# Reading the expert results back once the blocks that hold pairs are stored, through one room instead of three

## The diff under test

It has three parts. **One:** TensorE makes one more product beside the table (17 owners by 48 blocks, with a column that is 128 for a real expert and 0 for the seventeenth owner). VectorE sums from it, for each block pair `u`, the passes in which the pair's first block is owned by a real expert, and scales that to a count of the semaphore (`landed`, 32 per pass). SP loads the four counts into registers behind its last block load and waits for these instead of `32 * ITERS`. It still waits for all stores at its end. **Two:** both choices are read into `yrow`. All four groups' first choices are read first; a group's second choices are read into the same place once VectorE has added its first choices (`s_part`). **Three:** VectorE adds all first choices and then all second choices.

```diff
+            sp.wait_ge(s_landed, 1)
+            wanted = [sp.value_load(landed[0:1, u:u + 1], min_val=32, max_val=32 * ITERS)
+                      for u in range(PAIRS_IN_BODY)]
+            for u in range(PAIRS_IN_BODY):
+                sp.wait_ge(s_stored[u], wanted[u])
+            for k in range(TOPK):
+                for g in range(NG):
+                    if k == 1:
+                        sp.wait_ge(s_part, g + 1)
+                    ts = slice(g * GT, (g + 1) * GT)
+                    sp.dma_start(yrow[:, ts, 0:H], rs_v[:, k, ts, :]).then_inc(s_back[k][g], 16)
             for u in range(PAIRS_IN_BODY):
                 sp.wait_ge(s_stored[u], 32 * ITERS)
-            for g in range(NG):
-                ts = slice(g * GT, (g + 1) * GT)
-                sp.dma_start(yrow[:, ts, 0:H], rs_v[:, 0, ts, :]).then_inc(s_back[0][g], 16)
-                half, h0 = (yg[:, :, 0:H], g * GT) if g < NG // 2 else (res, g * GT - RING)
-                sp.dma_start(half[:, h0:h0 + GT, :], rs_v[:, 1, ts, :]).then_inc(s_back[1][g], 16)
...
-            nc.tensor.matmul(bank[5][0:1, 208:208 + NB], ecol[:, 2:3], owner[:, :],
+            nc.tensor.matmul(bank[5][0:1, 208:208 + NB], ecol[:, 2:3], owner[:, :], start=True, stop=True)
+            nc.tensor.matmul(bank[5][0:1, 272:272 + NB], ecol[:, 1:2], owner[:, :],
                              start=True, stop=True).then_inc(s_tab_ps, 1)
...
             dve.wait_ge(s_tab_ps, 1)
+            nc.vector.tensor_reduce(
+                filled[:, :], bank[5][0:1, 272:272 + NB].rearrange("p (i u s) -> p u i s", i=ITERS, s=2)[:, :, :, 0],
+                axis=AX.X, op=ALU.add)
             after(nc.vector.tensor_copy(table[0:1, 0, :], bank[5][0:1, 144:144 + NB]))
             nc.vector.tensor_copy(table[0:1, 1, :], bank[5][0:1, 208:208 + NB]).then_inc(s_table, 1)
+            nc.vector.tensor_scalar(landed[:, :], filled[:, :], 32.0 / P, None, ALU.mult).then_inc(s_landed, 1)
...
-            for g in range(NG):
-                for k in range(TOPK):
+            for k in range(TOPK):
+                for g in range(NG):
                     dve.wait_ge(s_back[k][g], 16)
+                    if k == 1:
+                        dve.wait_ge(s_part, g + 1)
                     for t in range(g * GT, (g + 1) * GT):
-                        r = second(t) if k else yrow[:, t, 0:H]
-                        last = nc.vector.scalar_tensor_tensor(x_sb[:, t, :], r, score[:, k, t:t + 1],
+                        last = nc.vector.scalar_tensor_tensor(x_sb[:, t, :], yrow[:, t, 0:H], score[:, k, t:t + 1],
                                                               x_sb[:, t, :], ALU.mult, ALU.add)
-                        if k == TOPK - 1:
+                        if k == 1:
                             last.then_inc(s_sum, 1)
                     if k == 0:
                         last.then_inc(s_part, 1)
-                        dve.wait_ge(s_part, g + 1)
```

More of the change, by code:

```diff
@@ L138, in adaln_moe_ffn @@
         table = sb("table", [1, 2, NB], I32)
+        filled = sb("filled", [1, PAIRS_IN_BODY])
+        landed = sb("landed", [1, PAIRS_IN_BODY], I32)
         yg = sb("yg", [P, RING, RW])
@@ L152, in adaln_moe_ffn @@
         yT = res[:, :, :].rearrange("p a b -> p (a b)").rearrange("p (b c s) -> p b c s", b=2, c=HC)
-        def second(t):
-            return yg[:, t, 0:H] if t < RING else res[:, t - RING, :]
         bank = [ctx.enter_context(nc.psum_tensor(f"bank{i}", [P, 512], FP32)) for i in range(8)]
@@ L211, in adaln_moe_ffn @@
         s_table = sem("s_table")
+        s_landed = sem("s_landed")
         s_yg = [sem(f"s_yg{u}") for u in range(PAIRS_IN_BODY)]
```

## The computation

```python
logits = x @ router_weight
topk_w, topk_i = jax.lax.top_k(logits, K)            # K = 2
topk_w = jax.nn.softmax(topk_w, axis=-1)
scores = jnp.einsum('tk,tke->te', topk_w, one_hot)
gu = jnp.einsum('th,ehf->tef', x, gate_up_proj) + gate_up_proj_bias
...
act = (up + 1.0) * glu
out = jnp.einsum('tei,eih,te->th', act, down_proj, scores)
out = out + jnp.einsum('te,eh->th', scores, down_proj_bias)
```

## Where the time went without the edit

| what | value |
|---|---|
| three runs | 188.4, 187.59, 185.32 us, median 187.59 |
| span of the profiled execution, first to last instruction | 185.1 us |
| its own whole time | not printed apart; the span lies 0.2 us under the fastest of the three runs |
| mean granted TensorE clock | 0.834 |
| busy: PE, DVE, ACT, POOL | 135.2, 115.6, 82.7, 90.6 us |
| last matmul ends, last store starts, first read back is issued | 156, 161.6, 163.8 us |

### One profiled run, no edit

The page is one execution under the profiler, slowest core; times in us unless marked ns, Lnnn a source line. Parts: engine busy times, 40 slices in busy tenths (PEclk is TensorE's granted clock), DMA queues, the critical chain, the costliest instruction groups (busy, mean ns, idle before and its releaser), DMA issues.

```text
span 185.1 us, 3421 instructions
## 1 busy us (share of the span) xinstructions
PE 135.2 (73%) x909; PEld 113.9 (62%) x910; DVE 115.6 (62%) x316; ACT 82.7 (45%) x172; POOL 90.6 (49%) x113
## 2 busy tenths in 40 slices
PE   6999999986193089999999999999999994000000
PEld 5749485836063056679899899899999983000000
DVE  0326878794893322244979878788788871006983
ACT  2224447474430942322566767676676764000000
POOL 6000487867878773000046675857667678710000
PEclk9999999998559755557999999999999999555555
DMA  4999723946829453610335365544665400029995
GB/s 129 281 343 348 224 84 76 344 145 197 311 80 268 168 178 134 170 58 4 103 102 162 117 206 148 158 147 144 197 184 185 145 30 28 0 63 359 355 384 200
DMA packets 30042, 32.21 MB, mean 174 GB/s; under 512 B 4954, under 2 KB 27982, under 8 KB 30032
## 3 DMA queue, kind: packets, MB, share of 16 engines
q1 hardware_dynamic: 24016, 21.57, 39.2%
q0 software_dynamic: 3840, 8.42, 13.0%
q10 hardware_dynamic: 2176, 2.10, 3.3%
HBM read 19.25 MB, written 14.84 MB: 184 GB/s over the span
## 4 chain that ended last, share of the span: by engine, by line
PE 66%; DVE 11%; issue 8%; DMA 7%; SPq 3%; POOL 2%; ACT 1%; POOLq 1%; DVEq 0%
PE bank L750 18%; PE bank L771 9%; PE bank L612 8%; PE bank L738 7%; DMA res<-pair_results 6%; PE bank L566 5%; PE bank L622 4%; PE bank L706 3%; PE bank L722 3%; PE bank L760 3%; PE bank L600 2%; SPq L365 2%; DVE topi L861 1%; POOL pair_results L448 1%; PE bank L587 1%
## 5 line engine op out<-in xcount | busy, mean ns | idle before, releaser
L448 POOL DMA_INDIRECT pair_results<-res,idx x48 | 48.2, 1004 | 43.3 <-ACT res L526 30.3
L420 POOL DMA_INDIRECT dispatched<-yrow,slot x32 | 36.5, 1141 | 26.3 <-DVE slot L881 17.4
L750 PE MATMUL bank<-wgu_hi,ygT_hi 128*128 x96 | 29.4, 306 | 0.0
L750 PE MATMUL bank<-wgu_raw,ygT_hi 128*128 x96 | 27.3, 284 | 0.0
L750 PE MATMUL bank<-wgu_hi,ygT_lo 128*128 x96 | 27.2, 283 | 0.0
L966 DVE TENSOR_TENSOR gub<-bank,gu_bias 128x256 f32<-128x256 f32 x48 | 18.1, 419 | 4.9 <-PE bank L750 4.6
L954 DVE TENSOR_TENSOR ygT_lo<-bank,ygT_hi 128x512 fp32r<-128x512 f32 x24 | 16.6, 691 | 7.0 <-ACT ygT_hi L509 5.9
L750 PEld LDWEIGHTS bank<-wgu_hi,ygT_hi 128*128 128x128 f32 x96 | 18.6, 194 | 0.3 <-issue 0.2
L750 PEld LDWEIGHTS bank<-wgu_raw,ygT_hi 128*128 128x128 f32 x96 | 18.7, 195 | 0.0
L750 PEld LDWEIGHTS bank<-wgu_hi,ygT_lo 128*128 128x128 f32 x96 | 18.6, 193 | 0.0
L771 PE MATMUL bank<-wd_hi,actT_hi 128*128 x48 | 15.6, 324 | 1.5 <-DVE actT_lo L959 1.5
(11 more groups left out here) (134 smaller groups left out, 262.8 us busy)
## 6 DMA issues: line engine op xcount, KB each, us to landing
yg<-dispatched SPq DMA_DIRECT2D x48, 128.5 KB, 2.5
wgu_raw<-in_L_ffn_gate_up_proj SPq DMA_DIRECT2D x8, 512.0 KB, 6.3
dispatched<-pad SPq DMA_DIRECT2D x4, 514.0 KB, 7.1
x_sb<-in_x SPq DMA_DIRECT2D x4, 512.0 KB, 4.9
wd_raw<-in_L_ffn_down_proj SPq DMA_DIRECT2D x8, 256.0 KB, 7.0
yrow<-pair_results SPq DMA_DIRECT2D x4, 512.0 KB, 7.2
out<-x_sb ACTq DMA_DIRECT2D x8, 256.0 KB, 5.0
yg<-pair_results SPq DMA_DIRECT2D x2, 512.0 KB, 6.2
```

The costliest lines, as they stand in the source:

```text
L420: nc.gpsimd.indirect_dma_start(out=xs, out_offset=bass.IndirectOffsetOnAxis(ap=slot[:, t, k:k + 1], axis=0), in_=yrow[:, t, :], in_offset= ...
L448: nc.gpsimd.indirect_dma_start(out=rs, out_offset=bass.IndirectOffsetOnAxis(ap=idx[:, s:s + 1], axis=0), in_=res[:, s, :], in_offset=None, ...
L750: last = nc.tensor.matmul(o, ygT[yp][:, u % 2, j, c, :], wgu[wp][:, bass.ds(e * (HC * F2) + c * F2, F2)], start=(c == 0 and n == 0), stop= ...
```

## A guess before measuring

The tail bounds the kernel, not TensorE: first read at 156.06, adds to 173.6, last write to 176.2, plus 0.3 for DMA gives span 176.5, 8.6 less than 185.1; median 187.59 becomes 179.0, range 175.7 to 181.8.

## On the chip

Faster: a run takes 3.3% less time than it did.

The changed kernel took 181.06 us at the median of four runs (179.85 to 183.3), the kernel before 188.0 beside it (185.32 to 189.53). The ratio is 0.967, with an interval of 0.962 to 0.973: faster by about 6.1 us. I had forecast 8.6. That 181.06 lies inside my range of 175.7 to 181.8 is no credit to the sum: the range reached so far only because it took in the late landings. The profiled execution took 180.93 us and its span is 179.0, so 1.9 us lie around the span; the 0.2 that I had put between the span before and the fastest run compared, it seems, two different executions. The spans, 185.1 and 179.0, differ by 6.1 as well.

The account below looks back on a forecast made before the run.

Parts of the forecast that it names:

- late landings: Rival at the tail: second reads share engines with output writes, take 7.2, not 4.2; gain 6.7, time 180.9; 8%.
- The gate: SP's wait before the first read: opens 2.19 after the 42nd store starts, first read at 156.06, 7.75 us earlier.
- The counts and the table: SP's four count loads and the extra table work on TensorE and VectorE: cost nothing, covered by waiting.
- From the first read to the first add: Start of the tail: first add 4.23 after the first read, at 160.29, as before.
- The adds: VectorE in the tail: 1.66 us per group, the 16 first adds from 160.29 to 166.93.
- The second reads: SP's reads of second choices: 4.2 each, last landing 171.2 against 171.9 when VectorE wants it, 0.7 to spare.
- slower rival: One room chains the tail's reads: end is first-read issue plus last landing plus 15.14; with gate shut, 192.4; 3%.
- The last write: Tail's end: 2.6 from the last adds' end at 173.6 to the span's end, giving 176.2.
- The DMA engines as a second limit: Tail transfers: 6.29 MB at 359 GB/s take 17.5 us, ending at 176.0 with gaps, last landing behind.
- my 0.3: Tail's end: 0.3 added to the adds' chain for the nearby DMA limit, giving 176.5.
- Stores and adds block each other: Rival at the first adds: POOL's last two stores delay them by up to 2 × 0.99; gain 6.6, time 181.0; 3%.

Follow-up runs that it names:

- two profiles of the kernel before: The kernel before, unchanged, profiled twice: first read at 163.81 and 164.87, tail 21.3 and 21.2; the second run's ratio 0.999.
- two experiments: Kernel before plus the counts, product, loads and waits, still waiting for all stores: ratio 0.995; the change with constants in place of its counts: 0.964.
- writes held back: The change, but ACT holds every output write back until the last read has landed: ratio 0.976 to the kernel before, tail 23.9.
- second room: The change with second choices read into the dead biases' room, all eight reads queued at once: ratio 0.957 to the kernel before, tail 20.7.
- six profiles with one room and free writes: The change twice, and its variants without gate, with constants, without empty stores, with dense rows: ratios 0.962 to 1.011 to the kernel before, tails 21.8 to 22.3.
- second profile of the change: The change run once more, unaltered, on the same chip: ratio 0.962 to the kernel before, tail 22.2.
- the gate in the old order: The change with reads and adds back in the former group order, second choices in the biases' room: ratio 0.967 to the kernel before, tail 21.6.

## Looking back

### Why the prediction was right in its direction and wrong in its size

**The gate** (7.75 sooner): right. In the profile the 42nd store opens it 2.15 later, where 2.19 was taken, and without the gate it is 9.92: 7.77 us. Removing the gate alone removes all of the gain. The first read was 0.68 later than forecast because the 42nd store was 0.72 later, which is less than the 1.06 between the two profiles of the kernel before. One reading was off: a store's bytes move not about 1 us after its start but 1.4 to 2 (the 40th starts at 151.29, and its bytes move from 152.7 to 153.3); nothing hangs on it.

**The counts and the table** (nothing): right, by two experiments.

**From the first read to the first add** (4.23): 4.08. Right.

**The adds** (1.66 a group): right, as long as data is there; the 16 first adds took 6.6 us, 160.82 to 167.46.

**The second reads: here it failed, and the last write with them.** I wrote "they fit, with 0.7 to spare" on a landing of 4.2. The four took 4.8, 4.8, 4.5 and 6.4. The last is issued when the first writes are, shares the engines with them, and came 1.7 later than VectorE wanted it. I had this as the rival of late landings, with 8%: in kind it is what happened. That its 180.9 is so near the 181.06 is luck, since it took 7.2 for the landing and left the last write at 2.6. With 6.4 in the formula of the slower rival the end is 156.74 + 6.4 + 15.14 = 178.3; the rest of the 179.0 is the last write.

What I had overlooked in weighing it: before, all reads were queued at once, so their long landings were mostly queue; I took the shortest row for a read that would meet no queue, but it meets the writes, and by the chain it is the one read with no slack. With the writes held back it took 5.2, so by that one profile the writes account for only 0.3 to 1.2 of its 5.5 to 6.4; the other 1.0 over my 4.2 is there without them, and what makes it is open. With its issue freed (second room) it was in SP's queue early enough to land at 15.0.

(The Trainium skill, "DMA: Bandwidth & Descriptors", Queues, rings and completion order, says that a DMA engine takes turns between queues, packet by packet.) The trace agrees in the kernel before, where reads (q1) and writes (q10) moved nearly the same from 175 to 179 us, but not in the change from 171.7 to 173.9, the end of the last read (packets, MB, share of 16 engines; before, then after):

```profile
q1 hardware_dynamic: 806, 0.81, 57.1%
q10 hardware_dynamic: 743, 0.73, 51.8%
```

```profile
q10 hardware_dynamic: 823, 0.80, 102.7%
q1 hardware_dynamic: 50, 0.05, 6.3%
```

Most of the last read was over by then, and its last 50 packets came late beside the writes; why these waited isn't shown.

**The last write** (2.6 from the last add to the end): 3.45. I took it from an end where two writes had the engines to themselves, each landing in 2.2; in the new order they follow six others and land in 2.8 to 3.7, in every profile with that order.

**The DMA engines as a second limit** (359 GB/s, 176.0): the idea was right and the rate too high. The tail ran at 328 to 340 over the reads; at the mean of the two, 334, the 6.29 MB would take 18.8 us and not 17.5 (an estimate from these two rows). For the bytes setting the end as much as the adds do speak the writes held back, where the adds ended 1.0 sooner and the kernel 1.6 later, and the six profiles with one room and free writes, where adds that ended 1.1 sooner brought 0.5 at most. I had let both limits bite at once for 0.3, and that was too little.

Summed: 0.53 at the first add, 1.45 by the last landing (2.2 longer, less the 0.7 to spare), 0.85 by the last write, less my 0.3, is 2.5, which is 179.0 − 176.5. In the second profile of the change the same terms are 0.5, 0.6 and 1.5, less 0.3: nearly the same total, 2.2 (its span is 178.7), split the other way. So it wasn't one late landing that cost the time. The step that failed was to price the tail as a chain of landings taken from nearly empty queues, 4.2 for a read and 2.6 from the last add to the end, where the transfers shared the engines and took up to 6.4 and 4.1. So of the 7.75 gained at the gate the tail took back 1.0 (22.3 in place of 21.3), where I had counted on another 0.85 from it.

**Stores and adds block each other:** no, as far as the adds go: four take 1.67 beside a store as without. (The Trainium skill, "SBUF — State Buffer", Who interferes with whom, calls the ports that VectorE and GpSimd share an exclusive lock and has the later of the two wait for the whole of the other; the trace shows no such wait on the adds.) The last two stores took 1.12 and 1.28 in place of 0.98. That the adds did it isn't shown: with the gate in the old order a store beside adds took 0.98, and the kernel before has stores of up to 1.22 with no add of results beside them.

### What to carry to other kernels

A wait for "all stores" at a loop that is built for the worst case also waits for the stores of nothing; count what must land and wait for that. When the stretch behind such a wait moves as many bytes as the DMA engines can carry, moving it earlier was worth the whole shift here, but every reordering in it must be priced as bytes in a shared queue, not as a chain of landings taken from an idle one. Where one of two terms comes out better and the total stays, as in the two profiles of the change, look for what the terms share. A room that is reused makes the last read wait for the engine that empties it, and that read then meets the writes it set free: look for a buffer that has just died, as the biases had here.

### What the runs showed of the hardware that was not expected

An indirect store all of whose rows are out of bounds occupies POOL as long as a full one (0.98 us) and counts on its semaphore 2.1 us after its start when nothing else moves, but 5.3 us after it beside reads (in the change, the stores at 155.88 and 157.17). It slows reads beside it: the fourth of four 512 KB reads landed at 8.7 to 9.1 us with such stores running and at 8.5 to 8.7 without. The pitch of the rows in SBUF, 1,028 or 1,024 bytes, made no difference to reads of 1 KB rows: the fourth landed at 8.8 us with 1,024.
